# Sixteen narrow heads: two PSUM banks for queries and keys, one for the turned rows, and arranged transposes one tile behind the products

### What does this kernel compute?

```python
def _L1_attn_a_ref(x, w_qkv, w_out):      # HEADS = 16, HEAD_DIM = 16
    b, s, _ = x.shape
    qkv = x @ w_qkv
    qkv = qkv.reshape(b, s, 3, HEADS, HEAD_DIM)
    q, k, v = (qkv[:, :, 0], qkv[:, :, 1], qkv[:, :, 2])
    q = q / scale
    scores = jnp.einsum('bqhd,bkhd->bhqk', q, k)
    ...
```

### Which lines change?

`ps_x` goes from two banks to one and `ps_qk` from one to two. The three-stage loop is written out anew. TensorE now does, for tile t: the products (values first, then queries and keys), the turning of the rows of tile t+1, and the arranged transposes of tile t-1. The wait for the fills stands ahead of the first products. ScalarE copies the values' high part first, then, once the transposes of tile t-1 are done, the high parts of queries and keys, then the high half of the next rows, then it evicts its two banks of the transposes of t-1. VectorE makes the values' rest, evicts its two banks of the transposes of t-1, then makes the rests of queries and keys, the rest of the next rows, and the scaling of the rows after those. The arranged buffer `st` stays single.

```diff
-        ps_x = b.ps("ps_x", [P, 2, 512])
-        ps_qk = b.ps("ps_qk", [P, 512])
+        ps_x = b.ps("ps_x", [P, 512])
+        ps_qk = b.ps("ps_qk", [P, 2, 512])
...
         @block.tensor
         def _(pe):
-            def step(i, one, two, three, least):
-                if three:
-                    t = i - 2
-                    pe.wait_ge(st_lo, 2 * t + 2)
-                    if least >= 3:
-                        pe.wait_ge(by_scalar, 2 * t)
-                        pe.wait_ge(by_vector, 2 * t)
-                    if least == 2:
-                        pe.wait_ge(filled, 8)
-                    for c in range(2 * NP):
-                        mm = pe.transpose(ps_t[...], st_flat[:, c * P:(c + 1) * P], g.ident[:])
-                    mm.then_inc(st_t_done, 1)
-                if two:
...
-                if one:
-                    if i >= 2:
-                        pe.wait_ge(xt_lo, i - 1)
-                    ln.tensor_transpose(pe, ps_x[:, i % 2], i)
-            unrolled(3, step)
+            def rows(t):
+                if t >= 1:
+                    pe.wait_ge(xt_lo, t)
+                ln.tensor_transpose(pe, ps_x, t)
+
+            def project(t):
+                pe.wait_ge(xt_hi, t + 1)
+                pe.wait_ge(xt_lo, t + 1)
+                if t >= 2:
+                    pe.wait_ge(st_lo, 2 * t - 2)
+                if t >= 1:
+                    pe.wait_ge(v_lo, t)
+                for out, cols, sem in ((ps_v[:, 0:D], slice(2 * D, 3 * D), v_done), (ps_qk[:, t % 2], slice(0, 2 * D), qk_done)):
...
+            def turn(t):
+                pe.wait_ge(st_lo, 2 * t + 2)
+                if t >= 1:
+                    pe.wait_ge(by_scalar, 2 * t)
+                    pe.wait_ge(by_vector, 2 * t)
+                for c in range(2 * NP):
+                    mm = pe.transpose(ps_t[...], st_flat[:, c * P:(c + 1) * P], g.ident[:])
+                mm.then_inc(st_t_done, 1)
+
+            rows(0)
+            pe.wait_ge(w_lo, 2)
+            pe.wait_ge(filled, 8)
+            for t in range(NT):
+                project(t)
+                if t + 1 < NT:
+                    rows(t + 1)
+                if t >= 1:
+                    turn(t - 1)
+            turn(NT - 1)
...
         @block.scalar
...
+            rows(0)
+            for t in range(NT):
+                act.wait_ge(v_done, t + 1)
+                act.activation(g.vx[:, :, t, :, 0:HD], values, ACT.Copy).then_inc(v_hi, 1)
+                act.wait_ge(qk_done, t + 1)
+                if t >= 1:
+                    act.wait_ge(st_t_done, t)
+                for a in range(2):
+                    act.activation(HIGH[a], twice[t % 2][a], ACT.Copy).then_inc(st_hi, 1)
+                if t + 1 < NT:
+                    rows(t + 1)
+                if t >= 1:
+                    keep(t - 1)
+            keep(NT - 1)
...
         @block.vector
...
+            for t in range(NT):
+                v.wait_ge(v_hi, t + 1)
+                v.tensor_tensor(g.vx[:, :, t, :, 2 * HD:3 * HD], values, g.vx[:, :, t, :, 0:HD].bitcast(F32),
+                                ALU.subtract).then_inc(v_lo, 1)
+                if t >= 1:
+                    keep(t - 1)
+                v.wait_ge(st_hi, 2 * t + 2)
+                for a in range(2):
+                    v.tensor_tensor(LOW[a], qk[:, t % 2, a], ONE_HIGH[a].bitcast(F32), ALU.subtract).then_inc(st_lo, 1)
+                if t + 1 < NT:
+                    rows(t + 1)
+                if t + 2 < NT:
+                    ln.vector_scale(v, t + 2)
+            keep(NT - 1)
```

More of the change, by code:

```diff
@@ L1654, in heads_projections @@
         block = ctx.enter_context(nc.Block())
-        qk = ps_qk[:].rearrange("p (a h c) -> p a h c", a=2, c=HD)
+        qk = ps_qk[:].rearrange("p s (a h c) -> p s a h c", a=2, c=HD)
         HIGH = (st[:, 0, :, 0:2, :], st[:, 1, :, 0:4:3, :])
@@ L1659, in heads_projections @@
         LOW = (st[:, 0, :, 3, :], st[:, 1, :, 1, :])
-        twice = [qk[:, a].unsqueeze(2).broadcast_to([P, H, 2, HD]) for a in range(2)]
+        twice = [[qk[:, s, a].unsqueeze(2).broadcast_to([P, H, 2, HD]) for a in range(2)] for s in range(2)]
         values = ps_v[:, 0:D].rearrange("p (n h c) -> p n h c", h=2, c=HD)
@@ L1670, in _ @@
         def _(pe):
-            def step(i, one, two, three, least):
-                if three:
-                    t = i - 2
-                    pe.wait_ge(st_lo, 2 * t + 2)
-                    if least >= 3:
-                        pe.wait_ge(by_scalar, 2 * t)
-                        pe.wait_ge(by_vector, 2 * t)
-                    if least == 2:
-                        pe.wait_ge(filled, 8)
-                    for c in range(2 * NP):
-                        mm = pe.transpose(ps_t[:, c // 4, (c % 4) * P:(c % 4 + 1) * P], st_flat[:, c * P:(c + 1) * P],
-                                          g.ident[:])
-                    mm.then_inc(st_t_done, 1)
-                if two:
[L1685 to L1698, removed]
-                if one:
-                    if i >= 2:
-                        pe.wait_ge(xt_lo, i - 1)
-                    ln.tensor_transpose(pe, ps_x[:, i % 2], i)
@@ L1703, in _ @@
-            unrolled(3, step)
+            def rows(t):
[10 more added lines that the diff above has]
+                for out, cols, sem in ((ps_v[:, 0:D], slice(2 * D, 3 * D), v_done), (ps_qk[:, t % 2], slice(0, 2 * D), qk_done)):
+                    for c in range(KD):
+                        cs = slice(c * P, (c + 1) * P)
+                        mm = split3(pe, out, (xt_h[:, t % 2, cs], xt_l[:, t % 2, cs]), (w_h[:, c, cols], w_l[:, c, cols]),
+                                    c == 0, c == KD - 1)
+                    mm.then_inc(sem, 1)
@@ new lines, in turn @@
+            def turn(t):
[4 more added lines that the diff above has]
+                for c in range(2 * NP):
+                    mm = pe.transpose(ps_t[:, c // 4, (c % 4) * P:(c % 4 + 1) * P], st_flat[:, c * P:(c + 1) * P],
+                                      g.ident[:])
+                mm.then_inc(st_t_done, 1)
+            rows(0)
+            pe.wait_ge(w_lo, 2)
@@ L1709, in _ @@
                 act.activation(w_h[:, :, cols], w[:, :, cols], ACT.Copy, scale=scale).then_inc(w_hi, 1)
[L1711 to L1731, removed]
@@ L1732, in _, with rows, keep @@
-            unrolled(3, step)
+            def rows(t):
+                act.wait_ge(ln.xn_read, t + 1)
+                if t >= 2:
+                    act.wait_ge(qk_done, t - 1)
+                act.activation(xt_h[:, t % 2], ps_x[:, 0:KD * P], ACT.Copy).then_inc(xt_hi, 1)
+            def keep(t):
+                act.wait_ge(st_t_done, t + 1)
+                for n in range(2):
+                    act.activation(g.qq[:, 4 * n:4 * n + 4, t * P:(t + 1) * P],
+                                   ps_t[:, n, :].rearrange("p (k c) -> p k c", c=P), ACT.Copy).then_inc(by_scalar, 1)
@@ L1768, in _, with rows, keep @@
-            unrolled(3, step)
+            def rows(t):
+                v.wait_ge(xt_hi, t + 1)
+                if t >= 2:
+                    v.wait_ge(qk_done, t - 1)
+                v.tensor_tensor(xt_l[:, t % 2], ps_x[:, 0:KD * P], xt_h[:, t % 2].bitcast(F32),
+                                ALU.subtract).then_inc(xt_lo, 1)
+            def keep(t):
+                v.wait_ge(st_t_done, t + 1)
+                for n in range(2, 4):
+                    v.tensor_copy(g.qk[:, 4 * n - NP:4 * n + 4 - NP, t * P:(t + 1) * P],
+                                  ps_t[:, n, :].rearrange("p (k c) -> p k c", c=P)).then_inc(by_vector, 1)
@@ new lines, in _ @@
+            ln.vector_scale(v, 0)
+            ln.vector_last(v)
+            ln.vector_scale(v, 1)
+            rows(0)
+            for n, (cols, scale) in enumerate(parts):
+                v.wait_ge(w_hi, n + 1)
+                v.scalar_tensor_tensor(w_l[:, :, cols], w[:, :, cols], scale, w_h[:, :, cols].bitcast(F32),
+                                       ALU.mult, ALU.subtract).then_inc(w_lo, 1)
+            for t in range(NT):
[11 more added lines that the diff above has]
+                    ln.vector_scale(v, t + 2)
```

### What did one profiled run look like?

How to read it: one execution, slowest core, us unless ns; L and a number is a source line. 1 busy time by engine, 2 the same in 40 slices (tenths; PEclk the granted TensorE clock), 3 DMA queues, 4 the chain that set the end, 5 groups by cost and what they waited for, 6 DMA issues and landing times. The chain is left out here.

```text
span 1371.5 us, 22302 instructions
## 1 busy us (share of the span) xinstructions
PE 1202.6 (88%) x7068; PEld 984.5 (72%) x7068; DVE 793.7 (58%) x1864; ACT 697.6 (51%) x1504; POOL 351.0 (26%) x347
## 2 busy tenths in 40 slices
PE   5977888888888889998999998789999986987798
PEld 3535676667667779997879998657777754874587
DVE  3745776577667556564335665568777736335421
ACT  3535666566667525553225554448888853222122
POOL 2641321232020040000000002016566555341033
PEclk9988999999999999999999999979999986996799
DMA  4200000000000320000000000000100300010000
GB/s 149 71 19 4 19 19 5 16 19 15 6 16 17 99 91 1 0 0 1 1 1 23 0 0 3 1 16 16 32 17 16 108 9 0 1 28 0 0 1 31
DMA packets 13100, 29.92 MB, mean 22 GB/s; under 512 B 2480, under 2 KB 8096, under 8 KB 12384
## 3 DMA queue, kind: packets, MB, share of 16 engines
q1 hardware_dynamic: 11792, 27.96, 6.6%
q10 hardware_dynamic: 1232, 0.98, 0.3%
HBM read 23.36 MB, written 1.11 MB: 18 GB/s over the span
## 5 line engine op out<-in xcount | busy, mean ns | idle before, releaser
L905 DVE TENSOR_REDUCE a_negmax<-a_ps_s 128x1 f32<-128x128 f32 (+7 forms) x128 | 96.1, 751 | 85.8 <-PE a_ps_s L758 84.2
L849 ACT ACTIVATE a_pt_h<-a_ps_t 128x512 fp32r<-128x512 f32 (+1 forms) x192 | 87.4, 487 | 84.2 <-PE a_ps_t L767 84.0
L767 PE MATMUL a_ps_t<-g_ident,g_space 128*128 128x128 f32 x576 | 88.7, 280 | 42.1 <-DVE a_q_l L938 23.7
L930 DVE TENSOR_TENSOR a_pt_l<-a_ps_t,a_pt_h 128x512 fp32r<-128x512 f32 (+1 forms) x192 | 101.1, 551 | 25.9 <-ACT a_pt_h L849 22.5
L2094 POOL TENSOR_TENSOR f_w2f_l<-g_space,f_w_l 128x512 fp32r<-128x512 f32 x72 | 91.8, 1286 | 76.9 <-ACT g_space L1989 76.4
L1982 ACT ACTIVATE f_w_l<-c_ps_t 128x512 fp32r<-128x512 f32 x144 | 86.2, 598 | 39.7 <-PE c_ps_t L1914 33.0
L837 ACT ACTIVATE g_space<-a_ps_s,a_negmax 128x128 f32<-128x128 f32 (+7 forms) x128 | 95.0, 742 | 21.2 <-DVE a_negmax L905 19.4
L66 PE MATMUL m_ps_b<-m_w_h,m_xt_h 128*128 128x352 f32 (+1 forms) x288 | 99.6, 346 | 2.0 <-DVE m_xt_l L1268 2.0
L767 PEld LDWEIGHTS a_ps_t<-g_ident,g_space 128*128 128x128 f32 x576 | 63.1, 143 | 47.8 <-DVE a_q_l L938 22.5
L67 PE MATMUL m_ps_b<-m_w_l,m_xt_h 128*128 128x352 f32 (+1 forms) x288 | 94.8, 329 | 0.0
L68 PE MATMUL m_ps_b<-m_w_h,m_xt_l 128*128 128x352 f32 (+1 forms) x288 | 94.6, 329 | 0.0
(11 more groups left out here) (368 smaller groups left out, 3522.5 us busy)
## 6 DMA issues: line engine op xcount, KB each, us to landing
a_wh<-wh SPq DMA_DIRECT2D x8, 576.0 KB, 3.6
g_space<-a_rows SPq DMA_DIRECT2D x16, 256.0 KB, 3.8
f_w_h<-c_qq SPq DMA_DIRECT2D x14, 256.0 KB, 3.7
g_space<-w SPq DMA_DIRECT2D x8, 397.0 KB, 5.5
c_qq<-w SPq DMA_DIRECT2D x1, 2048.0 KB, 9.5
mr_w_raw<-w SPq DMA_DIRECT2D x1, 1536.0 KB, 9.2
g_X<-x SPq DMA_DIRECT2D x1, 1024.0 KB, 5.5
g_space<-wb SPq DMA_DIRECT2D x1, 1024.0 KB, 4.6
```

The source lines that it names most:

```text
L767: mm = pe.transpose(ps_t[:, lt.slot(s, job), (k - k0) * P:(k - k0 + 1) * P], p[:, i % lt.SLOTS_P, k * P:(k + 1) * P], g.ident[:])
L849: act.activation(pt_h[:, lt.row(u) + k0:lt.row(u) + k1, i % 2 * P:(i % 2 + 1) * P], ps_t[:, lt.slot(s, job), 0:(k1 - k0) * P].rearrange("p ...
L905: v.tensor_reduce(negmax[:, i % lt.SLOTS_P:i % lt.SLOTS_P + 1], ps_s[:, i % 2].rearrange("p a c -> p (a c)")[:, 0:(q + 1) * P], AX, ALU.ma ...
L930: v.tensor_tensor(pt_l[at], ps_t[:, lt.slot(s, job), 0:(k1 - k0) * P].rearrange("p (k c) -> p k c", c=P), pt_h[at].bitcast(F32), ALU.subtr ...
```

### How long did it take before?

| | us |
|---|---|
| median of 3 runs | 1374.59 (1372.07 to 1375.68) |
| profiled execution, its own time | 1373.26 |
| span of the profile | 1371.5 |
| TensorE matmul busy in the span | 1202.6 (88%) |
| VectorE busy | 793.7 (58%) |
| ScalarE busy | 697.6 (51%) |
| GpSimd busy | 351.0 (26%) |

### Did it help?

Slower: a run takes 1.1% more time than it did.

The changed kernel takes 1391.45 us (median of 7 runs) against 1374.59 us for the kernel before; the ratio is 1.0106, with a 95% interval of 1.0075 to 1.0136, so it is about 1% slower. Seven executions of either kernel spread over 12 to 13 us, and the execution of the changed kernel that was profiled first is its shortest one (1380.1 us). So the stage is read from the traces by itself. From its first ScalarE copy to the first copy of the next stage it took 52.38 us before (849.61 to 901.99) and 66.66 us after (845.72 to 912.38): +14.28 us. All the rest of the program took 1319.1 us in the one trace and 1311.6 in the other, so the stage explains the result, and the smaller difference of the two spans (6.8 us) is a matter of the rest.

What follows compares the result with a forecast made beforehand. TensorE, in order, was taken to bound the stage, but not by its own work. Six intervals +9, end +2.7 and start +3.5 made +15 us; with slow stretches of +3 to +4 the forecast was 1393 us, range 1386 to 1402.

Steps and rivals of the forecast that it cites:

- slow stretches of TensorE's clock: In some tiles of the stage, TensorE's idle of some 2.5 us per tile brings slow stretches, +3 to +4 us in all.
- the ring: In each tile, products, arranged transposes, VectorE's eviction, rests and next rows' half become one loop of 6.8 us, 1.5 more.
- the six intervals: Six tile intervals in the stage, each 6.8 us, 1.5 more than before, together give +9 us.
- A tile of 6.8 us: Steady tile: 2.58 us from products to turned rows, then transposes, eviction, rests, next half and hand-overs; 1.5 us more than before.
- The start: Up to the second products: the fills' wait moves ahead of the first products, putting the second near 865.8, +3.5 us.
- The end: After the last products, eviction and rests stand between two runs of transposes: +2.7 us.
- The single arranged buffer: ScalarE can write a tile's high parts only when the previous tile's transposes have read the buffer; VectorE first evicts those transposes.
- The strongest way to the other side: VectorE's and ScalarE's work hides under the transposes: 4.4 us a tile, start still pays 3.5, about 1372 us; no separate chance.

### Why was the prediction right?

**The outcome.** 1393 us was forecast, within 1386 to 1402, with 0.93 on slower: 15 us for the stage and 3 to 4 for slow stretches of TensorE's clock. Measured were 1391.45 us, 16.9 over the kernel before (the ratio's interval, 1.0075 to 1.0136, is 10 to 19 us). The main cause is the ring: in the changed kernel each tile's products wait for VectorE's rest of the next rows, which stands behind its rests of queries and keys, which stand behind its eviction of the transposes, which TensorE does after the products of the same step. A tile takes 6.73 us instead of 5.32, and the six intervals between products make 7.8 of the 14.3 us that the stage is longer. With the next rows' halves (the high part and the rest of the turned rows) alone moved ahead of that work, a tile takes 4.20 us, the stage 51.3 instead of 66.7 us, and the kernel 1371.2 us, the same as the kernel before within its interval (ratio 0.9945 to 1.0010).

**The terms.** The prediction added durations of the old trace along the new order. A tile of 6.8 us was forecast, 6.73 measured. The six intervals were to cost +9 and cost +7.8. About half of the difference is that the forecast set 5.32 against all six, while the first of them had taken 5.96 us in the kernel before, at a mean clock of 0.88; the rest is the tile, 6.73 and not 6.8. The start, with the wait for GpSimd's fills ahead of the first products, was to cost 3.5 and cost 3.8 us. Two sizes in it were off and partly cancel: the first products, at a granted clock of 0.50, took 4.18 us and not 3.7, and the work between them and the second ones 2.34 us and not the 2.55 that the forecast left for it. The end was to cost 2.7 and cost 2.7, but not quite by the path that was named: the forecast put VectorE's eviction and rests between two runs of transposes, and ScalarE's high parts and eviction ended 0.17 us behind those. Together 15 forecast, 14.3 measured.

**The start is the smaller part.** With only the wait for the fills put back, the second products came 6.0 us sooner, yet the kernel took 1386.25 us, still 1.0105 times the kernel before (1.0051 to 1.0159), and its undisturbed tiles still 6.73 us.

**The single arranged buffer was named, and is not the lock by itself.** The prediction said both that the arranged buffer is single, so that ScalarE's high parts wait for the transposes, and that VectorE first evicts those. With two arranged buffers and the order kept, ScalarE was done early, the undisturbed tiles stayed at 6.72 us and the kernel at 1394.96 us. The eviction (1.29 us) had hidden the high parts (1.08 us) all along: two paths of nearly equal length ran side by side, and taking this one away gains nothing. The other way round was not run. With one buffer and the eviction out of the way, the rests would still wait for the high parts, which in the traced tile ended at 867.61, 0.15 us before the eviction (867.76); by that estimate the ring would stay closed as well.

**The clock.** The prediction expected slow stretches in some tiles, 3 to 4 us in all, from an idle of some 2.5 us per tile. The first trace of the changed kernel shows none in its steady tiles, with an idle of 2.42 us in each; a second trace shows two tiles at 0.79 and 0.80, +3.1 us together. Of four traces with the ring closed (the changed kernel twice, two buffers, the fills put back) three have two such tiles each. The kernel with the halves moved ahead, whose steady tiles have no idle, has no such tile among them, and the kernel before (1.02 us of idle in a steady tile) has one, the first, at 0.88. That one comes right behind a wait of 2.11 us, and the end of the kernel with the halves moved, at a mean clock of 0.86, holds a wait of 2.26 us. That ties the slow tiles to the idle time by company; no run took the idle time away while it kept the ring, and why one execution has none stays open. The Trainium skill, "TensorE: Matmul & The Clock Gate", section "HAM oscillation — how this bites in real kernels", describes a matmul kernel in which a wait for a DMA behind every burst of matmuls makes each next burst start at the lower clock; its waits are longer than the 2.42 us here. The traces agree only in part, since here it is two tiles in an execution, and not the same ones in every trace.

**The strongest way to the other side** was that ScalarE's and VectorE's work would hide under the transposes, with tiles of 4.4 us and a time of 1372. In the changed order it does not hide; with the halves moved it does, the halves under the transposes and the other work under the products, at 4.20 us a tile and 1371.2 us.

### What carries over to other kernels?

When a stage is put one tile later on one engine, follow one whole turn from an instruction back to itself through every engine's order: where that ring is longer than the busy time of TensorE, as here (6.73 us against 4.3), its length is the tile's time. Put what releases the slowest engine's next work first on the helper engines, ahead of work that itself waits for that engine. A second buffer helps only if no other path of the same length stays behind it, and a wait moved to a loop's front should be one that the first iteration needs.

### What did the runs show that was not expected?

Outside this stage the traced executions took from 1311.6 us (first trace of the changed kernel) to 1327.8 us (two arranged buffers), though that code is the same in all of them. A change of 14 us in one stage therefore shows more cleanly in its trace than in a few whole times.

Moving the halves leaves TensorE busy without a gap in the steady tiles, yet the kernel gains little over the one before. Its second products come 15.39 us into the stage instead of 12.62 and its end, from the last products, takes 10.86 us instead of 7.20, at a mean clock of 0.86: start and end give back 6.4 of the 7.5 us that its six steady intervals (25.06 us instead of 32.56) gain.
